# A graph kernel's row numbers for its gathers copied in two parts per chunk, without the wait at the fifth gather

**Trace summary.** The page is one execution under the profiler, slowest core; times in us unless marked ns, Lnnn a source line. Parts: engine busy times, 40 slices in busy tenths (PEclk is TensorE's granted clock), DMA queues, the critical chain, the costliest instruction groups (busy, mean ns, idle before and its releaser), DMA issues. The chain is left out here.

```text
span 4274.0 us, 51934 instructions
## 1 busy us (share of the span) xinstructions
PE 2957.0 (69%) x16304; PEld 2594.2 (61%) x16304; DVE 1196.4 (28%) x2874; ACT 399.8 (9%) x1010; POOL 2469.6 (58%) x2784
## 2 busy tenths in 40 slices
PE   3767767656777775676667666666767777777886
PEld 3656555655666655565556555555667666666775
DVE  4222222222222221222222222233333333333323
ACT  1000000000000000000000000001111111112232
POOL 5666656656655666666666656665545545545333
PEclk8877768877877877777777787778888888878998
DMA  6333333433433332333232332234544454544675
GB/s 166 112 114 111 112 107 114 122 96 108 125 106 120 90 91 86 92 88 89 87 93 85 92 99 83 86 90 124 158 157 138 150 159 143 163 149 143 211 248 200
DMA packets 276981, 524.37 MB, mean 123 GB/s; under 512 B 60783, under 2 KB 180331, under 8 KB 276716
## 3 DMA queue, kind: packets, MB, share of 16 engines
q0 software_dynamic: 121152, 331.40, 26.4%
q1 hardware_dynamic: 154396, 190.17, 13.9%
q10 hardware_dynamic: 1296, 1.24, 0.1%
HBM read 458.71 MB, written 63.91 MB: 122 GB/s over the span
## 5 line engine op out<-in xcount | busy, mean ns | idle before, releaser
L678 POOL DMA_INDIRECT arena<-rows_dram,arena x2396 | 2273.8, 949 | 1110.2 <-issue 719.4
L1864 PE MATMUL bank<-arena 128*128 128x128 f32 x4836 | 958.5, 323 | 640.9 <-issue 388.1
L1864 PEld LDWEIGHTS bank<-arena 128*128 128x128 f32 x4836 | 831.7, 229 | 765.1 <-issue 539.6
L1459 DVE TENSOR_TENSOR arena<-arena,bank 128x256 f32 x807 | 339.6, 421 | 2387.4 <-remote 1516.9
L1868 PE MATMUL bank<-arena 128*128 128x128 f32 x4836 | 849.1, 314 | 101.4 <-issue 97.2
L1868 PEld LDWEIGHTS bank<-arena 128*128 128x128 f32 x4836 | 753.5, 227 | 126.3 <-issue 124.9
L1719 PE MATMUL bank<-arena 128*128 128x256 f32 x2400 | 671.6, 414 | 208.8 <-issue 112.3
L1719 PEld LDWEIGHTS bank<-arena 128*128 128x128 f32 x2400 | 466.7, 208 | 298.9 <-issue 246.7
L1381 DVE TENSOR_TENSOR arena<-bank,arena 128x1408 f32<-128x1408 f32 x222 | 355.5, 1604 | 12.9 <-issue 11.6
L709 POOL COPY arena<-arena 128x11 int32 (+1 forms) x220 | 43.4, 197 | 447.2 <-PE bank L1868 317.1
L1784 PE MATMUL bank<-arena 128*128 128x256 f32 x576 | 175.0, 471 | 57.9 <-ACT arena L914 36.9
(11 more groups left out here) (227 smaller groups left out, 1525.0 us busy)
## 6 DMA issues: line engine op xcount, KB each, us to landing
arena<-in_L_ffn_W_dram SPq DMA_DIRECT2D x112, 512.0 KB
arena<-in_L_ffn_W_dram SPq DMA_DIRECT2D x44, 1024.0 KB
arena<-rows_dram,arena POOLq DMA_INDIRECT x2418
xs_dram<-zslot SPq DMA_DIRECT2D x25, 1224.0 KB
arena<-xs_dram SPq DMA_DIRECT2D x56, 136.0 KB
rows_dram<-arena SPq DMA_DIRECT2D x50, 128.0 KB
arena<-in_L_gnn_weights_dram SPq DMA_DIRECT2D x6, 1024.0 KB
arena<-ys_dram SPq DMA_DIRECT2D x8, 640.0 KB, 7.9
```

The lines of the kernel that those rows point to most:

```text
L678: nc.gpsimd.indirect_dma_start(out=gath[:, slot, :], out_offset=None, in_=rows_dram[l], in_offset=bass.IndirectOffsetOnAxis(ap=idx_ring[:, ...
L1459: nc.vector.tensor_tensor(acc, acc, edge_bank(l, s, q)[:, 0:KD * WC].rearrange("p (k r n) -> p k r n", k=KD, r=REL), ALU.add).then_inc(S[" ...
L1864: nc.tensor.matmul(edge_bank(l, s, q)[:, 0:WC], gath[:, slot, 0:P], onehot[:, slot, :], start=first, stop=last)
```

**Old kernel.**

| what | before |
|---|---|
| time, median of 3 runs | 4268.6 us (4251.54 to 4301.3) |
| the profiled execution's own time | 4275.82 us |
| its span in the profile | 4274.0 us |
| TensorE matmul busy | 2957.0 us (69%) |
| GpSimd busy | 2469.6 us (58%) |
| of it the gathers (L678) | 2273.8 us |
| VectorE busy | 1196.4 us (28%) |
| granted TensorE clock, mean | 0.794 |

**Computes.**

```python
def _rgcn_layer(x, W, root, bias, src, dst, seg):     # 3 layers
    agg = segment_sum(x[src], seg, num_segments=8 * 3125)   # seg = edge_type * 3125 + dst
    agg = agg.reshape(8, 3125, -1)
    return einsum('rnd,rde->ne', agg, W) + x @ root + bias
...
x = x + gnn(xn) + mix(xn)
x = x + ffn(layernorm(x))     # 8 experts, 2 per node
```

**Change tried.** GpSimd copies a full chunk's row numbers in two parts, of five and six, each directly ahead of its own gathers; each copy waits only for the groups that its own part's slots belong to. The wait for the fourth gather's landed rows goes. The count in `ix_ready` follows (two signals per full chunk).

```diff
--- before.py
+++ after.py
@@ -48,7 +48,9 @@
 RN = RING + WN
 TC = P * REL
 AHEAD = 2
-REST_AFTER = (4,)
+PARTS = ((0, 5), (5, 6))
+PARTS_L = 2 * CPS * (NSPAN - 1) + 2 + 1
+assert LAST_CHUNK <= PARTS[0][1] and sum(n for _, n in PARTS) == CH
 
 OWN = 2
 MW = 64
@@ -695,33 +697,36 @@
                 with pool.If(outside < 1):
                     wait(pool, "rows_st", 16 * (NT - 1) * l)
 
-                    def ring(s, a, n):
-
-                        used = -(-CH * (a + 1) // GT)
+                    def copied(s, a, k):
+                        return PARTS_L * l + 2 * CPS * s.m + 2 * a + k + 1 - AHEAD
+
+                    def ring(s, a, at, n):
+
+                        used = -(-(CH * a + at + n) // GT)
                         if is_first(s):
-                            freed = GROUPS * (l - 1) + (SG * (NSPAN - 1) - (-CH // GT) if a == 0 else GROUPS) if l > 0 else 0
+                            freed = GROUPS * (l - 1) + (SG * (NSPAN - 1) + used if a == 0 else GROUPS) if l > 0 else 0
                         else:
                             freed = GROUPS * l + SG * (s.m - 1) + used
                         wait(pool, "group_mm", freed)
                         if l > 0 and is_first(s) and a == CPS - 1:
                             wait(pool, "miss_mm", l)
-                        part = idx_part if l > 0 and is_first(s) and a == 0 else idx_i[:, bass.ds(CH * (CPS * s.m + a), n)]
-                        nc.gpsimd.tensor_copy(idx_ring[:, CH * a:CH * a + n], part).then_inc(S["ix_ready"], 1)
+                        first = CH * (CPS * s.m + a) + at
+                        part = idx_part[:, at:at + n] if l > 0 and is_first(s) and a == 0 else idx_i[:, bass.ds(first, n)]
+                        nc.gpsimd.tensor_copy(idx_ring[:, CH * a + at:CH * a + at + n], part).then_inc(S["ix_ready"], 1)
 
                     def span(s):
-                        for a, n in chunks_of(s):
+                        for a, tiles in chunks_of(s):
                             if l == 0 and is_first(s) and a < AHEAD:
                                 continue
-                            ring(s, a, n)
-                            if l > 0 and is_first(s) and a == 1:
-
-                                wait(pool, "last_st", 16 * l)
-                            wait(pool, "ix_ready", CHUNKS * l + CPS * s.m + a + 1)
-                            pool.nop(nofuse=True)
-                            for j in range(n):
-                                gather(CH * a + j)
-                                if j in REST_AFTER:
-                                    wait_apart(pool, s_gath[CH * a + j - 1], gathered(l, CH * a + j - 1, s.m))
+                            for k, (at, n) in enumerate(PARTS if tiles == CH else ((0, tiles),)):
+                                ring(s, a, at, n)
+                                if l > 0 and is_first(s) and a == 1:
+
+                                    wait(pool, "last_st", 16 * l)
+                                wait(pool, "ix_ready", copied(s, a, k))
+                                pool.nop(nofuse=True)
+                                for j in range(at, at + n):
+                                    gather(CH * a + j)
                         if final and not (is_int(s.m, 0) or is_int(s.m, 1)):
                             scatter(s.m - 2, s.par)
 
@@ -1420,7 +1425,7 @@
                             if final and is_last(s):
                                 if q == LAST_FREE:
 
-                                    dve.wait_ge(S["ix_ready"], CHUNKS * LAYERS)
+                                    dve.wait_ge(S["ix_ready"], PARTS_L * LAYERS - AHEAD)
                                     nc.vector.memset(zsig[:, 0:1], 0.0).then_inc(S["low_free"], 1)
                                 if q == LAST_X2:
                                     clean(l, t, P)
```

**Forecast.** GpSimd was taken as the tighter side for most of layers one and two, TensorE in the third. Gains of 54 + 62 = 116 us, less 30 us for TensorE's waits for VectorE's adds, left 86 us: 4183 us, range 4090 to 4280.

**After the run.** Slower: a run takes 0.9% more time than it did.

| what | before | after |
|---|---|---|
| time, median of 21 runs each | 4268.6 us (4246.11 to 4306.93) | 4313.63 us (4287.2 to 4332.15) |
| ratio to the kernel before, 95% interval | | 1.009 (1.0064 to 1.0116) |
| the profiled execution's own time | 4275.82 us | 4327.97 us |
| its span in the profile | 4274.0 us | 4326.2 us |
| GpSimd busy | 2469.6 us | 2516.8 us |

What follows compares the result with a forecast made beforehand.

Steps and rivals of the forecast that it cites:

- That wait costs 1.04 us, and a chunk gains 0.37 us: GpSimd's chunk: removing the landed-row wait saves 1.04 us, the second copy costs 0.67 us; 81 us over 220 copies.
- GpSimd is the tighter side: Ring of 33 slots between GpSimd and TensorE: GpSimd is the tighter side for most of the first two layers.
- a gain of 54 us: Shorter chunks: 81 us if GpSimd always set the pace, less 27 us lost in the third layer.
- A third of the waits for free slots, 62 us.: Layers one and two: a first part needs two finished groups, not four; a third of 127.6 and 58.8 us gained.
- In the third layer the shorter chunk returns as longer waits for TensorE.: Third layer, where TensorE sets the pace: a third of the 81 us, 27 us, is lost.
- The wait kept the gathers from crowding the DMA queues, and without it rows land later.: Rival: TensorE stalls 1 us more per chunk, giving about 4410 us; slower by over 1% had chance 0.14.

**Why the prediction was wrong.**

**The main cause.** The change took a pause out of GpSimd's stream of gathers: the wait, at a chunk's fifth gather, until the fourth one's rows had landed. Gathers in close succession hold up TensorE's results and those that wait for them. With that wait alone taken out the kernel before became 7.5% slower (1.0748, 1.0704 to 1.0793); with it alone put back the changed kernel took 0.9861 of the kernel before (0.9825 to 0.9898), 2.3 points less than without it. The way to the measured 1.009 (1.0064 to 1.0116) has three steps, each run on top of the one before: without the wait 1.0748; the second copy, which is a shorter pause, brings it to 1.0373; the refill of five slots ahead of the other six brings it to 1.009.

**"That wait costs 1.04 us, and a chunk gains 0.37 us" (81 us in all).** The prediction priced the wait for landed rows as GpSimd's time alone. The subtraction was right: without waits for TensorE a chunk went from 15.47 to 15.15 us. The step that failed is the premise ahead of it, that GpSimd is the tighter side, so that its saved time is the loop's, and with it that a shorter pause costs TensorE nothing. In place of a gain of 54 us (the 81 us less a third), the second copy in place of the wait cost 3.7% when it was run without the finer refill (1.0373, 1.032 to 1.0426; some 154 us of 4134.74). In the first two layers GpSimd's waits for free slots grew from 170.7 to 249.1 us, and in the second layer rows that had lain ready 20 us ahead of their matmul now lay ready 28 us ahead. The busy shares and a chunk that ran without a wait had suggested a GpSimd at its limit; the test that I did not make was whether TensorE ever waited for a row. Before the change only 25.6 us of idle time ahead of the edge matmuls (of both their rows, where 1341.9 us had other ends) had ended with a landed row.

**What the pause does.** GpSimd's pace reaches TensorE's loop even where no row is waited for. With the second layer's gathers left out, TensorE did 2173 matmul records in 300 us of that layer where the changed kernel does 1034. That run also takes away GpSimd's own 45.45 us a span, so it shows that TensorE's loop is not slow by itself, and not how much a pause can win. With gathers of 64 bytes a row in place of 1 KB, at 8 GB/s in place of 89, it stayed at 1044: the bytes are not it. One place in the third layer of the changed kernel shows what it looks like (all engines, start and duration in us; the last bracket is the idle time before):

```profile
...
3534.22 1.95 PE L1778 MATMUL bank<-arena 128*128 128x128 f32 x16
...
3536.40 0.95 POOL L680 DMA_INDIRECT arena<-rows_dram,arena  x1 [0.30 <-issue]
...
3536.67 0.38 PE L1748 MATMUL bank<-br_sb,ones 1*128 1x8 f32 x2
...
3537.53 0.83 PE L1873 MATMUL bank<-arena 128*128 128x128 f32 x6
...
3538.90 0.95 POOL L680 DMA_INDIRECT arena<-rows_dram,arena  x1 [0.30 <-issue]
3539.85 0.19 POOL L715 COPY arena<-arena 128x5 int32 x1
...
3543.34 0.95 POOL L680 DMA_INDIRECT arena<-rows_dram,arena  x1 [0.30 <-issue]
...
3544.82 1.14 ACT L919 ACTIVATE arena<-bank,b1c 128x128 f32<-128x128 f32 x4 [10.75 <-remote]
...
3546.11 3.33 PE L1789 MATMUL bank<-arena 128*128 128x256 f32 x7 [7.74 <-issue]
3548.50 0.17 DVE L1257 COPY arena<-bank 128x8 f32<-128x8 f32 x1 [13.23 <-remote]
...
```

The expert's hidden matmuls (L1778) have their end at 3536.17 in the records, but ScalarE, which waits for them, starts at 3544.82 after 10.75 us of idle time. The router's product (L1748) ends at 3537.05, and VectorE starts on it at 3548.50, after 13.23 us. Between 3536.17 and 3548.50 GpSimd starts eight gathers and a copy. TensorE's 7.74 us of idle time ahead of L1789, which multiplies what ScalarE makes of L1778's result, ends after that ScalarE work does. The trace's semaphore updates show the same: the two signals came at 3544.11 and 3548.48. The Trainium skill says in "Perfetto Trace Analysis", section "Per-instruction lifecycle: what the profiler-reported window actually captures", that the end shown for a TensorE instruction is an estimate, and that the semaphore is updated only when PSUM has acknowledged the writes. The trace agrees: a busy row of TensorE need not be finished work, here by 7.9 and 11.4 us.

I took the delay from the recorded end of every group of edge tiles (all of a layer but its first 15 and last 8 groups) to the next signal of a finished group, by how much of the 3 us around the end (2 us ahead, 1 us behind) GpSimd spent in a gather. Where TensorE is several groups behind, the next signal can be that of an earlier group, so these delays are at least this long:

| kernel, layer | under 30% | 30 to 65% | over 65% |
|---|---|---|---|
| before, second | 0.15 us (11 groups) | 2.72 us (100) | 3.00 us (135) |
| after, second | 0.06 us (18) | 1.71 us (101) | 2.72 us (127) |
| after, third | 0.03 us (43) | 1.63 us (78) | 4.09 us (125) |
| 64 bytes a row, second | 0.15 us (20) | 2.14 us (96) | 2.39 us (130) |
| without the second layer's gathers, second | 0.01 us (246) | | |

Without gathers no group was late, although TensorE then works at its densest. Within one kernel the table shows only that the two go together; it is the run without gathers, and the pauses below, that tell which makes which. The granted clock does not explain the delays: in the third layer after the change the 111 groups that ended beside dense gathers at the upper level (2.4 GHz) were 4.34 us late on average, and the 16 that ended with few gathers at the lower level (1.2 GHz) 0.06 us. By which path a gather's issue delays a group's signal, or the matmuls themselves, isn't shown by any run. The Trainium skill's "Trainium Architecture — The Big Picture", section "What this means for kernel authors", has VectorE and GpSimd alone contending among the engines at SBUF. No run here shows whether SBUF, which holds the slots, is the path, but the case is one in which TensorE is held up by GpSimd's work.

**It is the length of the pause.** Pause beyond the usual 0.30 us gaps, per chunk of eleven gathers, all copies counted (each copy is 0.20 + 0.77 - 0.30 = 0.67 us; a memset here is a write of one element per partition by GpSimd, between the two parts, that GpSimd itself waits for):

| wait for free slots | kernel | pause per chunk | time, as a ratio to the kernel before |
|---|---|---|---|
| whole chunk | before, without the landed-row wait | 0.67 us | 1.0748 |
| whole chunk | two copies, no landed-row wait | 1.34 us | 1.0373 |
| whole chunk | before | 1.71 us | 1 |
| by parts | the change | 1.34 us | 1.009 |
| by parts | the change and one memset | 1.57 us | 1.0053 |
| by parts | the change and the landed-row wait | 2.09 us | 0.9861 |
| by parts | the change and four memsets | 2.21 us | 0.9783 |

In both families more pause is less time; in the second, the intervals of the ratios at 1.34 and 1.57 us overlap, and so do those at 2.09 and 2.21 us, while the step between these pairs is clear. Four one-element memsets on GpSimd, which wait for nothing outside it, do at least as much as the wait for landed rows: that wait helped by what it cost. In the second layer the two fastest kernels have reached the other limit. With four memsets a chunk takes GpSimd 16.01 us, three of them 48.03 us, and a span took 48.1 us at the median; rows then lay ready only 1 us ahead of their matmul. There GpSimd does set the time, so a longer pause should cost; this was not tried.

**"A third of the waits for free slots, 62 us."** The gain of the finer refill is real and was sized too small: taken back alone it costs 2.8 points (1.0373 against 1.009), some 117 us of 4134.74, nearly double the 62 us. GpSimd's idle time ahead of its copies was 556.5 us without it and 452.1 us with it; why that pays although TensorE waits for no row is left open.

**"In the third layer the shorter chunk returns as longer waits for TensorE."** It returned as 196.7 us of waits ahead of the scatters (34.9 us before), and it was not neutral: the change in the third layer alone gave the whole loss (1.0087, 1.006 to 1.0114). I had counted that layer as a lost gain of 27 us and not as a place where the others could be slowed. Why it is the third layer that loses and not the first two isn't shown by any run.

**"The wait kept the gathers from crowding the DMA queues, and without it rows land later."** The side of this rival was right, its mechanism wrong: a gather's rows landed 1.46 us after its instruction ended with the wait and without it, and TensorE stalled on no row. Its price of 1 us per chunk rested on stalls that did not occur.

**What to carry to other kernels.**

Before a gap on one engine is booked as a cost, look whether anybody waits for that engine's product: where rows lay ready 20 us ahead, a faster producer gained nothing and hurt. Gathers issued by GpSimd are not free for the others: in a loop that mixes them with matmuls, try a pause every five or six gathers, and find its length by measurement (here 0.75 and 0.87 us more per chunk than the change had were worth 2.3 and 3.1 points). And read a TensorE row together with the start of whoever waits for it, since the recorded end was up to 11.4 us early here.

**What the runs showed of the hardware that I had not expected.**

- A TensorE loop that takes 49.4 us a span beside gathers takes 24.0 us without them, though it never waited for a row; with 64-byte rows it takes 48.6 us. GpSimd's own work is 45.45 us of the 49.4.
- Signals of finished matmuls came on average 0.01 to 0.15 us after the recorded end while GpSimd issued few or no gathers, and at least 2.4 to 4.1 us after it while it issued them densely.
- The mean granted clock did not rank these kernels: in the second layer it was 0.78 in the changed kernel and 0.73 in the fastest one (four memsets); only without gathers, with TensorE busy throughout the 300 us shown, it stayed at 1.00.
- A one-element memset on GpSimd with a wait for its own signal lengthened the pause behind a copy by 0.22 to 0.23 us and not by the 0.97 us of a copy: the 0.77 us ahead of the first gather are paid once.
